# Expert outputs added to their tokens by accumulating scatters in place of a gathering stage

**Profile.** One profiled execution on the slowest core, in us unless ns is written; L12 is line 12 of the kernel. 1 busy time (PEld: TensorE's weight loads), 2 busy tenths in 40 slices (PEclk: granted clock), 3 DMA queues, 4 the chain that ended last, 5 costly groups with the idle time before them and its releaser, 6 DMA issues. The chain is left out here.

```text
span 1887.0 us, 34585 instructions
## 1 busy us (share of the span) xinstructions
PE 1509.7 (80%) x12314; PEld 978.4 (52%) x12315; DVE 1086.5 (58%) x1835; ACT 763.0 (40%) x1412; POOL 615.0 (33%) x763
## 2 busy tenths in 40 slices
PE   4649878988888994778999988837689999999910
PEld 2436655656566673344555554426656666666600
DVE  3957996898699763586777764225922222222233
ACT  3436544645554551225555544613023333333300
POOL 2612722352253235324434332325021111111066
PEclk9759999988998997789999998965589999999965
DMA  3010002000200001353444432173211111111145
GB/s 56 1 23 7 13 12 41 13 12 20 34 13 13 19 25 51 105 164 100 119 127 134 119 114 63 32 245 133 86 45 44 44 45 47 47 44 44 31 124 152
DMA packets 112460, 120.91 MB, mean 64 GB/s; under 512 B 17980, under 2 KB 99656, under 8 KB 112328
## 3 DMA queue, kind: packets, MB, share of 16 engines
q1 hardware_dynamic: 100304, 96.01, 17.4%
q0 software_dynamic: 6528, 17.83, 3.5%
q10 hardware_dynamic: 5496, 5.27, 0.9%
HBM read 79.34 MB, written 35.13 MB: 61 GB/s over the span
## 5 line engine op out<-in xcount | busy, mean ns | idle before, releaser
L1647 DVE TENSOR_REDUCE attend_block_max<-ps 128x10 f32<-128x1280 f32 x128 | 190.4, 1490 | 103.4 <-PE ps L1861 102.7
L2378 DVE TENSOR_TENSOR experts_silu<-ps,experts_sig 128x512 f32<-128x512 f32 x72 | 49.8, 692 | 321.6 <-ACT experts_sig L2329 321.6
L1774 ACT ACTIVATE attend_probs<-ps 128x1280 f32<-128x1280 f32 x128 | 157.3, 1238 | 115.9 <-PE ps L1880 115.7
L538 POOL TENSOR_TENSOR delta_o_rms<-delta_o_rms,minus_half 128x16 f32<-128x16 f32 x32 | 97.5, 3046 | 296.9 <-DVE delta_o_rms L1149 242.8
L2246 POOL DMA_INDIRECT experts_x_in<-xn_by_token,row_token x72 | 68.3, 949 | 376.1 <-PE ps L2259 319.7
L1579 POOL TENSOR_SCALAR_AFFINE_SELECT attend_probs<-attend_probs 128x384 f32<-128x384 f32 x128 | 72.8, 569 | 206.3 <-ACT attend_probs L1774 206.3
L2269 PE MATMUL ps<-w_gate,experts_xT 128*128 x288 | 137.1, 599 | 0.7 <-issue 0.7
L2285 PE MATMUL ps<-w_down,experts_hT 128*128 x576 | 136.2, 380 | 0.4 <-issue 0.4
L2269 PE MATMUL ps<-w_up,experts_xT 128*128 x288 | 135.3, 592 | 0.0
L2329 ACT ACTIVATE experts_sig<-ps 128x512 f32<-128x512 f32 x72 | 43.0, 597 | 208.6 <-PE ps L2269 208.6
L2285 PEld LDWEIGHTS ps<-w_down,experts_hT 128*128 128x128 f32 x576 | 103.9, 190 | 11.8 <-issue 0.6
(11 more groups left out here) (253 smaller groups left out, 3215.3 us busy)
## 6 DMA issues: line engine op xcount, KB each, us to landing
parts<-attend_part SPq DMA_DIRECT2D x32, 384.0 KB, 2.7
x<-parts SPq DMA_DIRECT2D x192, 64.0 KB, 2.2
attend_stack<-parts SPq DMA_DIRECT2D x192, 64.0 KB, 2.2
y_by_expert<-experts_y SPq DMA_DIRECT2D x72, 128.0 KB
delta_x_in<-in_x SPq DMA_DIRECT2D x32, 128.0 KB, 5.6
delta_x_res<-in_x SPq DMA_DIRECT2D x32, 128.0 KB
x_by_token<-delta_x_res SPq DMA_DIRECT2D x32, 128.0 KB
attend_x_b<-x_by_token SPq DMA_DIRECT2D x8, 512.0 KB, 4.5
```

Source lines behind the costliest of these rows:

```text
L538: nc.gpsimd.tensor_tensor(o_rms[:, n % 2], o_rms[:, n % 2], minus_half[:, 0:HEADS], ALU.pow).then_inc(rms_ready, 1)
L1647: nc.vector.tensor_reduce(block_max[:, b % 2, h, :], scores(query_banks(a)).rearrange("p (c n) -> p c n", n=P), AX_X, ALU.max).then_inc(ma ...
L1774: nc.scalar.activation(probs[:, v % PROBS, :], scores(key_banks(v)), ACT.Exp).then_inc(exp_done, 1)
```

**Old kernel.**

- median of 3 executions: 1886.31 us (1882.24 to 1887.44)
- profiled execution: its time: 1888.74 us
- profiled execution: its span: 1887.0 us
- mean granted TensorE clock: 0.878 of full speed
- busy share of the span: TensorE 80%, VectorE 58%, ScalarE 40%, GpSimd 33%
- the stretch 1368 to 1798 us: TensorE busy 423.08 of 430 us, GpSimd 68.31, DMA engines at 0.14
- the stretch 1798 to 1887 us: TensorE busy 0.29 of 89 us, GpSimd 60.51, VectorE 31.03, DMA engines at 0.48

**Computes.**

```python
def _moe(x_flat, Wr, Wg, Wu, Wd):
    logits = x_flat @ Wr.T                                   # 8 experts
    top_logits, top_idx = jax.lax.top_k(logits, TOP_K)       # 2 of them for each token
    probs = jax.nn.softmax(top_logits, axis=-1)
    cw = jnp.zeros((T, NUM_EXPERTS)).at[jnp.arange(T)[:, None], top_idx].add(probs)
    hg = jnp.einsum('eih,th->eti', Wg, x_flat)
    hu = jnp.einsum('eih,th->eti', Wu, x_flat)
    y = jnp.einsum('ehi,eti->eth', Wd, jax.nn.silu(hg) * hu)
    return jnp.einsum('eth,te->th', y, cw)
...
return residual + moe_out
```

**Modification.**

`y_by_expert` and the stage `combine` go. `experts` first writes x1 to a DRAM tensor `sum_by_token`; ScalarE scales y by the pair's share as it copies it; GpSimd adds each tile of y to its tokens' rows in DRAM with an accumulating indirect DMA, each one waiting for the one before; at the end four DMAs copy the sums from DRAM to the output, in rows of 4 KB. Padding rows add to 128 spare rows. For that `route` makes two tables, `row_token` and `row_share`, in groups of four pairs: VectorE compares for four pairs at once, GpSimd multiplies in the values (a new step), and matmuls of 144 columns instead of 72 sum them up. Two buffers (`PLACES`) in place of four hold a group each.

```diff
 route, VectorE
-for n in range(2 * TILES):
-    i, r = n // 2, n % 2
-    if n >= PLACES:
-        dve.wait_ge(found_rows, n - PLACES + 1)
-    nc.vector.tensor_scalar(at_row[:, n % PLACES], number[:], in_tile[:, r, i:i + 1], None, ALU.is_equal)
-    nc.vector.tensor_scalar(token_at[:, n % PLACES], tile_no[:], row_tile[:, r, i:i + 1], token[:, i:i + 1],
-                            ALU.is_equal, ALU.mult)
+for r in range(2):
+    for kind, of in enumerate((token[:], share[:, r, :])):
+        step(nc.vector.tensor_copy(values[:, :, r, :, kind], of.rearrange("p (g i) -> p g i", i=2)))
+for g in range(TILES // 2):
+    if g >= PLACES:
+        dve.wait_ge(found_rows, g - PLACES + 1)
+    nc.vector.tensor_tensor(at_row[:, g % PLACES],              # [P, 2, 2, P]
+                            number[:] broadcast, in_tile[:, :, 2 * g:2 * g + 2] broadcast, ALU.is_equal)
+    if g >= PLACES:
+        dve.wait_ge(placed, g - PLACES + 1)
+    nc.vector.tensor_tensor(in_row_tile[:, g % PLACES],         # [P, 4, ROW_TILES]
+                            tile_no[:] broadcast, row_tile[:, :, 2 * g:2 * g + 2] broadcast, ALU.is_equal)
...
-dve.wait_ge(found_rows, 2 * TILES)
+dve.wait_ge(found_rows, TILES // 2)
 step(nc.vector.tensor_copy(row_token[:], ps[:, 7, 0:ROW_TILES]))
+step(nc.vector.tensor_copy(row_share[:], ps[:, 7, ROW_TILES:2 * ROW_TILES]))
+step(nc.vector.tensor_scalar(real[:], row_share[:], 0.0, None, ALU.not_equal))
+step(nc.vector.tensor_tensor(of_token[:], ps[:, 7, 0:ROW_TILES], real[:], ALU.mult))
+step(nc.vector.tensor_scalar(padding[:], row_share[:], 0.0, spare[:, 0:1], ALU.is_equal, ALU.mult))
+step(nc.vector.tensor_tensor(row_sum[:], of_token[:], padding[:], ALU.add))
 route, GpSimd
+for g in range(TILES // 2):
+    pool.wait_ge(matched, 2 * g + 2)
+    if g >= PLACES:
+        pool.wait_ge(found_rows, g - PLACES + 1)
+    nc.gpsimd.tensor_tensor(value_at[:, g % PLACES],            # [P, 4, 2, ROW_TILES]
+                            in_row_tile[:, g % PLACES] broadcast, values[:, g] broadcast, ALU.mult)
 route, TensorE
-for n in range(2 * TILES):
-    pe.wait_ge(placed, 2 * n + 2)
-    nc.tensor.matmul(ps[:, 7, 0:ROW_TILES], at_row[:, n % PLACES], token_at[:, n % PLACES], ...)
+for g in range(TILES // 2):
+    pe.wait_ge(matched, 2 * g + 2)
+    pe.wait_ge(placed, g + 1)
+    for n in range(4):
+        m = nc.tensor.matmul(ps[:, 7, 0:2 * ROW_TILES], at_row[:, g % PLACES, n // 2, n % 2],
+                             value_at[:, g % PLACES, n].rearrange("p a n -> p (a n)"), ...)
+    m.then_inc(found_rows, 1)
 experts, the DMA queue of SyncE
-with sp.Fori(0, N // 2) as jj:
-    for s in range(2):
-        j = jj * 2 + s
-        sp.wait_ge(y_ready, j + 3)
-        sp.dma_start(y_dram[bass.ds(j * P, P), :], y[:, s]).then_inc(stored[s], 16)
+for t in range(SEQ_TILES):
+    at = slice(t * BATCH, (t + 1) * BATCH)
+    sp.dma_start(sum_dram[0:TILES * P, :].rearrange("(i p) d -> p i d", p=P)[:, at, :], x1[:, at, :])\
+        .then_inc(sum_set, 16)
+sp.wait_ge(added, 16 * N)
+for t in range(SEQ_TILES):
+    sp.dma_start(out.rearrange("(b t c q) d -> t c b (q d)", t=SEQ_TILES, b=BATCH, q=4)[t],
+                 sum_dram[0:TILES * P, :].rearrange("(t b c q) d -> t c b (q d)", t=SEQ_TILES, b=BATCH,
+                                                    q=4)[t]).then_inc(stored, 16)
 experts, GpSimd
+def add(j):
+    pool.wait_ge(y_ready, j + 3)
+    if j:
+        pool.wait_ge(added, 16 * j)
+    else:
+        pool.wait_ge(sum_set, 16 * SEQ_TILES)
+    nc.gpsimd.indirect_dma_start(sum_dram, bass.IndirectOffsetOnAxis(ap=row_sum[:, j:j + 1], axis=0),
+                                 y[:, j % 2, :], None, compute_op=ALU.add).then_inc(added, 16)
+
+for j in range(N + BEHIND):                                     # BEHIND = 7
+    if j < N:
+        gather(j)
+    if j >= BEHIND:
+        add(j - BEHIND)
 experts, ScalarE
 if not isinstance(j, int) or j >= 2:
-    act.wait_ge(stored[s], (j - s) * 8)
-nc.scalar.copy(y[:, s], ps[:, Y_BANK[s], 0:DIM]).then_inc(y_ready, 1)
+    act.wait_ge(added, (j - 1) * 16)
+nc.scalar.activation(y[:, s], ps[:, Y_BANK[s], 0:DIM], ACT.Copy, scale=row_share[:, at(j)]).then_inc(y_ready, 1)
-combine(nc, x1, share, slot, y_dram, out)                       # the whole stage
```

More of the change, by code:

```diff
@@ L40, in delta_moe_kernel @@
         xn_dram = nc.dram_tensor("xn_by_token", (TILES * P, DIM), F32, kind="Internal").ap()
-        y_dram = nc.dram_tensor("y_by_expert", (ROW_TILES * P, DIM), F32, kind="Internal").ap()
+        sum_dram = nc.dram_tensor("sum_by_token", (TILES * P + P, DIM), F32, kind="Internal").ap()
         constants(nc, ident, minus_half)
@@ L52, in delta_moe_kernel @@
             slot = moe.enter_context(nc.sbuf_tensor("slot", [P, 2, TILES], I32))
+            row_share = moe.enter_context(nc.sbuf_tensor("row_share", [P, ROW_TILES], F32))
+            row_sum = moe.enter_context(nc.sbuf_tensor("row_sum", [P, ROW_TILES], I32))
             tile_expert = moe.enter_context(nc.sbuf_tensor("tile_expert", [P, ROW_TILES], I32))
@@ L56, in delta_moe_kernel @@
             route(nc, ps, ident, minus_half, x1, y2, w_ln2, WrT, WgT, WuT, WdT, wg, wu, wd, w_landed, share, slot,
-                  tile_expert, row_token, xn_dram)
-            experts(nc, ps, ident, wg, wu, wd, w_landed, tile_expert, row_token, xn_dram, y_dram)
-            combine(nc, x1, share, slot, y_dram, out)
+                  tile_expert, row_token, row_share, row_sum, xn_dram)
+            experts(nc, ps, ident, wg, wu, wd, w_landed, tile_expert, row_token, row_share, row_sum, x1, xn_dram,
+                    sum_dram, out)
 def wait_apart(eng, sem, value, passed):
@@ L1949, in route @@
 def route(nc, ps, ident, minus_half, x1, xn, w_ln2, WrT, WgT, WuT, WdT, wg, wu, wd, w_landed, share, slot, tile_expert,
-          row_token, xn_dram):
+          row_token, row_share, row_sum, xn_dram):
     G = 4
+    PLACES = 2
     with ExitStack() as ctx:
@@ L1989, in route @@
         row_tile_i = sb("row_tile_i", [P, 2, TILES], I32)
-        at_row = sb("at_row", [P, 4, P])
-        token_at = sb("token_at", [P, 4, ROW_TILES])
+        at_row = sb("at_row", [P, PLACES, 2, 2, P])
+        in_row_tile = sb("in_row_tile", [P, PLACES, 4, ROW_TILES])
+        value_at = sb("value_at", [P, PLACES, 4, 2, ROW_TILES])
+        values = sb("values", [P, TILES // 2, 2, 2, 2])
+        real, of_token, padding = sb("real", [P, ROW_TILES]), sb("of_token", [P, ROW_TILES]), sb("padding", [P, ROW_TILES])
+        spare = sb("spare", [P, 1])
         past, past_sum = sb("past", [P, ROW_TILES, EXPERTS]), sb("past_sum", [P, ROW_TILES])
@@ L2000, in route @@
                                                                 sem("found_rows"), sem("xn_stored"))
-        passed = sem("passed")
-        NUMBERS = 7
-        PLACES = 4
+        tiles_known, matched, passed = sem("tiles_known"), sem("matched"), sem("passed")
+        NUMBERS = 8
         with nc.Block() as block:
@@ L2045, in _ @@
                                allow_small_or_imprecise_dtypes=True).then_inc(numbered, 1)
+                nc.gpsimd.iota(spare[:], pattern=[[0, 1]], base=TILES * P, channel_multiplier=1,
+                               allow_small_or_imprecise_dtypes=True).then_inc(numbered, 1)
                 nc.gpsimd.memset(ones[:], 1.0).then_inc(numbered, 1)
@@ L2062, in _ @@
                     nc.gpsimd.tensor_tensor(rms[:], ssq_eps[:], minus_half[:, 0:G], ALU.pow).then_inc(rms_ready, 1)
+                pool.wait_ge(tiles_known, 1)
+                for g in range(TILES // 2):
[3 more added lines that the diff above has]
+                    nc.gpsimd.tensor_tensor(value_at[:, g % PLACES],
+                                            in_row_tile[:, g % PLACES].unsqueeze(2).to_broadcast([P, 4, 2, ROW_TILES]),
+                                            values[:, g].rearrange("p r i k -> p (r i) k").unsqueeze(3)
+                                            .to_broadcast([P, 4, 2, ROW_TILES]), ALU.mult).then_inc(placed, 1)
             @block.tensor
@@ L2087, in _ @@
                 nc.tensor.matmul(ps[:, 6, 0:TILES * EXPERTS], ones[:], flat, start=True, stop=True).then_inc(counted, 1)
-                for n in range(2 * TILES):
-                    pe.wait_ge(placed, 2 * n + 2)
-                    nc.tensor.matmul(ps[:, 7, 0:ROW_TILES], at_row[:, n % PLACES], token_at[:, n % PLACES], start=(n == 0),
-                                     stop=(n == 2 * TILES - 1)).then_inc(found_rows, 1)
+                for g in range(TILES // 2):
[3 more added lines that the diff above has]
+                        m = nc.tensor.matmul(ps[:, 7, 0:2 * ROW_TILES], at_row[:, g % PLACES, n // 2, n % 2],
+                                             value_at[:, g % PLACES, n].rearrange("p a n -> p (a n)"),
+                                             start=(g == n == 0), stop=(4 * g + n == 2 * TILES - 1))
+                    m.then_inc(found_rows, 1)
             @block.vector
@@ L2183, in _ @@
```

(48 more changed lines are left out.)

**Outcome.** New time over old: 0.9748, so faster.

The kernel went from 1884.28 us (median of 4) to 1837.13 us (median of 4, 1834.30 to 1838.84). The ratio is 0.9748 with a 95% interval of 0.9725 to 0.9771: 47 us, 2.5%, faster. The profiled execution took 1838.84 us with a span of 1837.1.

The account below looks back on a forecast made before the run. The prediction took TensorE to limit the expert loop and a separate 88.3 us stage to bound the kernel's end. Its sum was 1886 - 60 (tail) + 14 (table) + 2 (seeding) = 1842 us, range 1822 to 1868.

Parts of the forecast that it names:

- the scatters cost the loop nothing: Expert loop: accumulating scatters of 3.5 to 5 us each, one after another, fit in 5.82 us a tile; loop keeps pace.
- strongest way to the other side: Expert loop: scatters of about 8 us, 72 in a chain, set the pace; 158 us more, about 2000 us; slower 0.10.
- The tail: Behind the last copy of y: two scatters (about 7 us), 4 MB copy (likely 18), issue and finish (3); about 28 us, 60 saved.
- The table: Routing's table of rows: sixteen groups take 41 to 54 us, 41 taken, in place of 27; 14 us more.
- The round through VectorE, GpSimd and TensorE over two buffers: Table of rows: a group's round takes 5.1 to 6.8 us, with two buffers 2.6 to 3.4 us a group.
- The start of the loop: Start of the experts: seeding the sum with x1 crowds the first gathers, 2 us more.

**Why the prediction was right, and where its terms were off.**

The main cause of the gain: the kernel before ended with a stage of its own, 88.3 us, in which GpSimd issued 64 gathers at 1.25 us each; the change does the additions beside the expert loop, where GpSimd and the DMA engines had time to spare, and 23.8 us are left behind the last copy of y. That is 64.5 us. Some 17.5 us of it are given back, 11.6 in the stage that makes the table of rows and 5.9 at the start of the loop and in it (5.3 and 0.6). 1842 us were predicted, 1837.13 were measured.

- **That the scatters cost the loop nothing** was right. The prediction estimated 3.5 to 5 us for each and compared that with the loop's 5.82 us a tile. From one scatter to the next it is 4.4 to 4.6 us behind the loop, and over 320 us of the loop TensorE does 1211 matmuls without a gap in both kernels. The condition is a real one: with every scatter issued twice the kernel took 2045.37 us, a tile took 8.56 us, and the copy of y waited for the scatters. That is the mechanism that the prediction named as its strongest way to the other side, at about 8 us a scatter. A single chain, at up to 4.56 us a tile, has about 1.3 us to spare.
- **The tail**, what is left behind the last copy of y, was predicted at 28 us and measured at 23.84. The two scatters took 8.29 us where 7 were put in; the copy of 4 MB from DRAM to the output took 15.55 us with issue and finish where 21 were (18 and 3). A plain store of 4 MB from SBUF had landed in 12.4 us, so reading beside writing cost less than was put in. The rows of 4 KB account for about 2 us of this: with rows of 1 KB the stretch took 17.6 us, and the kernel 1836.82 us.
- **The table** was predicted to cost 14 us more and cost 11.6: by itself, with the old storing and combining left in place, it made the kernel slower by 6 to 14 us (1897.31 against 1887.85 us). That the two numbers are close is partly luck. The 14 us were meant for the sixteen groups alone, 41 us in place of 27, and the groups took 35.3 in place of 27.6, 7.7 more. The other 3.8 us are steps that the sum left out: four copies before the first group, the first group's way through three engines, and the instructions that make the share and the row of the sum.
- **The round through VectorE, GpSimd and TensorE over two buffers** was the mechanism that the prediction named for the table, and the rows show it, but its parts were off. GpSimd's multiplication of 576 elements took 1.15 us, not 1.9. The eight half-matmuls took 1.22 us, not 1.7 to 3.4, because TensorE's granted clock rose in the stage (0.50 of full speed, its level of 1.2 GHz, in 1342 to 1350 us; 0.89 on average from 1350 to 1372); at 0.50 they took about 2.1 (4.18 for sixteen). VectorE's two comparisons took 1.65 us, not 1.2, because the first of them took 1.29 beside GpSimd's multiplication and 0.69 without it. So a group took 2.15 us in most rounds, not 2.6. Why the clock rose stays open: in the kernel before, TensorE was busy without a gap in the same stage (23.00 of 23 us, as was VectorE, which the prediction took for what paced it) and stayed at 0.50.
- **The round trip is not the whole limit of the table.** With four buffers for the groups in place of two the stage got 5.2 us shorter, but a group still took 1.92 us: VectorE's comparison of 288 elements took 0.44 us by itself and 1.40 beside GpSimd's multiplication. The Trainium skill, "SBUF — State Buffer", section "Who interferes with whom", says that a VectorE instruction with two SBUF inputs contends with a GpSimd instruction that reads SBUF, and that the order of issue decides which of the two blocks. These rows agree with it: the comparison of 288 elements started 0.44 us after the multiplication and ended 0.31 us after it.
- **The start of the loop** is the step that was mis-sized most in proportion: "seeding the sum with x1 crowds the first gathers: 2 more". It stood for the write of x1 to the sums beside the first gathers. The first product came 5.3 us later after the first gather (10.95 us in place of 5.62), because the write of x1 held the DMA engines at a share of 1.06 to 1.08. With that write issued earlier, in the routing, the stretch was 5.66 us again. The Trainium skill, "DMA: Bandwidth & Descriptors", section "Issuing engines are not separate DMA queues", says that transfers started by different engines run on the same 16 DMA engines and interleave; here the median landing of the first six gathers was 7.0 us, against 2.8 over all 72.

The errors partly cancelled, so the total came nearer than its terms: 4.5 us too many in the tail and 2.4 in the table (itself a difference of 6.3 too many in the groups and 3.8 left out), 3.9 too few at the start and in the loop (predicted 2, measured 5.9), together the 3 us by which the forecast gain of 44 fell short of 47.

**What to carry to other kernels.**

A stage that one engine paced by issuing could be moved here beside a loop that another engine paced. Where that is tried, compare the chain that is moved (here up to 4.6 us a tile) with the loop's time for one turn (5.82), and look at what is left behind the last turn (here 23.8 us). Ask also when the moved work is prepared: here a bulk write that no scatter needed for some 28 us delayed the small loads that were due at that moment by 5.3. And work for an engine that had been idle was not free in the table, where it alternated with two others (35.3 us in place of 27.6).

**What the runs showed of the hardware that was not expected.**

- An accumulating scatter of 128 rows of 1 KB kept GpSimd for 1.55 to 1.64 us; a gather of the same size took it 0.95 us in the stage that is gone and 0.99 (median) between the scatters. In a chain the next scatter started 4.0 to 4.6 us after the one before.
- A copy of 4 MB from DRAM to DRAM, reading and writing, took 15.55 us with its issue and the finish, 3.2 us more than the 12.4 us in which a store of 4 MB from SBUF landed.
- VectorE's comparison of 512 elements took 0.69 us with GpSimd idle and 1.29 us where it started during GpSimd's multiplication.
